# Zeroing only the unfilled rows of a mixture-of-experts buffer, with the router and the experts one attention group earlier

**Profile.** The page is one execution under the profiler, slowest core; times in us unless marked ns, Lnnn a source line. Parts: engine busy times, 40 slices in busy tenths (PEclk is TensorE's granted clock), DMA queues, the critical chain, the costliest instruction groups (busy, mean ns, idle before and its releaser), DMA issues.

```text
span 1151.3 us, 18567 instructions
## 1 busy us (share of the span) xinstructions
PE 1064.2 (92%) x6436; PEld 493.5 (43%) x6436; DVE 846.4 (74%) x1169; ACT 742.2 (64%) x1442; POOL 533.8 (46%) x500
## 2 busy tenths in 40 slices
PE   5998987996999999999997999999999999999975
PEld 4871221221222222222223999999932222222244
DVE  7869877986688888888885555555578888888005
ACT  5860654775577777777774566566577777777930
POOL 2341070064039877776680000000068787887773
PEclk9995888999899999999997999999999999999997
DMA  5639734038211325525322577766686695675556
GB/s 169 163 119 261 221 130 85 2 47 335 47 28 21 48 72 148 147 105 141 110 64 57 179 204 218 215 193 202 186 136 92 144 145 92 90 152 69 75 76 219
DMA packets 138585, 149.96 MB, mean 130 GB/s; under 512 B 31936, under 2 KB 120512, under 8 KB 136448
## 3 DMA queue, kind: packets, MB, share of 16 engines
q1 hardware_dynamic: 110384, 95.36, 32.6%
q0 software_dynamic: 26880, 53.00, 19.9%
q10 hardware_dynamic: 1232, 0.42, 0.1%
HBM read 73.59 MB, written 73.70 MB: 128 GB/s over the span
## 4 chain that ended last, share of the span: by engine, by line
PE 56%; POOL 16%; DVE 12%; DMA 8%; issue 6%; ACT 2%; SPq 0%; POOLq 0%; DVEq 0%; ACTq 0%
PE psum L258 15%; PE psum L1132 13%; POOL XB L614 13%; PE psum L1052 12%; PE psum L1166 12%; DVE qmax L823 6%; DMA ring<-xg 3%; DMA QS<-mrows 3%; PE psum L1208 2%; POOL attn L621 1%; PE psum L1228 1%; POOL attn_lo L626 1%; DMA attn_inv<-inv 1%; DVE stats L780 1%; DVE mparts L937 1%
## 5 line engine op out<-in xcount | busy, mean ns | idle before, releaser
L823 DVE TENSOR_REDUCE qmax<-psum 128x1 f32<-128x1024 f32 x512 | 604.4, 1219 | 113.2 <-PE psum L1052 112.2
L713 ACT ACTIVATE probs<-psum 128x512 f32<-128x512 f32 x1024 | 551.3, 600 | 209.4 <-PE psum L1166 187.3
L1166 PE MATMUL psum<-QS,KS 99*128 99x512 bf16 x1024 | 319.3, 385 | 17.1 <-DMA QS<-mrows 15.1
L614 POOL DMA_INDIRECT XB<-yg,slots x128 | 198.9, 1554 | 288.3 <-DMA yg<-y_sb 240.4
L1052 PE MATMUL psum<-KS,QS 96*128 96x512 bf16 x1024 | 321.7, 397 | 11.4 <-DVE qmax L823 9.6
L1132 PE MATMUL psum<-probs,V 128*32 128x512 f32 x2048 | 275.4, 610 | 3.4 <-ACT probs L713 2.8
L1166 PEld LDWEIGHTS psum<-QS,KS 99*128 99x128 bf16 x1024 | 94.6, 97 | 353.5 <-ACT probs L713 261.5
L1052 PEld LDWEIGHTS psum<-KS,QS 96*128 96x128 bf16 x1024 | 95.9, 99 | 114.0 <-DVE qmax L823 44.6
L600 POOL DMA_INDIRECT xg<-XB,slots x128 | 123.1, 962 | 42.1 <-issue 40.8
L970 DVE TENSOR_TENSOR fx_lo<-psum,fx_hi 128x512 fp32r<-128x512 f32 x72 | 49.8, 692 | 57.9 <-ACT fx_hi L722 57.9
L258 PE MATMUL psum<-w_hi,fx_hi 128*128 x288 | 87.7, 304 | 2.2 <-issue 1.4
(11 more groups left out here) (183 smaller groups left out, 1086.5 us busy)
## 6 DMA issues: line engine op xcount, KB each, us to landing
xg<-ring POOLq DMA_DIRECT2D x16, 1170.0 KB, 11.0
ring<-xg SPq DMA_DIRECT2D x72, 260.0 KB, 3.0
yg<-y_sb SPq DMA_DIRECT2D x72, 256.0 KB, 2.2
QS<-q_parts SPq DMA_DIRECT2D x96, 128.0 KB
XB<-x_in SPq DMA_DIRECT2D x16, 512.0 KB, 5.8
attn_num<-O_sb SPq DMA_DIRECT2D x64, 64.0 KB
num_sb<-attn_num SPq DMA_DIRECT2D x8, 512.0 KB, 5.8
out<-XB SPq DMA_DIRECT2D x8, 512.0 KB, 8.3
```

The source lines that it names most:

```text
L614: pool.indirect_dma_start(XB[:, t, 0:D], None, yg[:, :], bass.IndirectOffsetOnAxis(slots[:, k, t:t + 1], 0), compute_op=ALU.add).then_inc( ...
L713: act.activation(probs[s % 2][:, r, :], banks[bank_of(u, p, n == NGRP - 1)][:, :], ACT.Exp, scale=SCALE).then_inc(exp_done, 1)
L823: dve.tensor_reduce(qmax[:, v:v + 1], psum[:, at:at + 2 * BANK], AX_X, ALU.max).then_inc(mx_read, 1)
L1166: pe.matmul(banks[bank_of(u, p, last_group)], KS[p][0:KROWS + 3, P * kt:P * (kt + 1)], QS[p][0:KROWS + 3, r, BANK * qb:BANK * (qb + 1)], s ...
```

**Starting point.**

| | before |
|---|---|
| time, median of 3 | 1151.38 us (1148.68 to 1152.19) |
| the profiled execution: time, span | 1153.35 us, 1151.3 us |
| TensorE busy | 1064.2 us (92%) |
| VectorE busy | 846.4 us (74%) |
| ScalarE busy | 742.2 us (64%) |
| GpSimd busy | 533.8 us (46%) |
| `xg<-ring` (the zeroing) | 16 transfers of 1170.0 KB |

**Computes.**

```python
xn = _layernorm(x, axis=-1)
q = (xn @ Wq).reshape(B, T, 16, 16)
k, v = ...                                    # 4 groups, each repeated for 4 heads
weights = softmax(einsum('bqhd,bkhd->bhqk', q, k) * SCALE)
attn = einsum('bhqk,bkhd->bqhd', weights, v).reshape(B, T, 256) @ Wo
scores = sigmoid(xf @ router_weight.T)
s_choice = scores + router_bias               # best 2 of 4 expert groups, then best 4 experts
w = scores of the 4 picked / (their sum + 1e-20) * 2.5
for e in range(16):
    y_e = silu(xf @ w_gate[e].T) * (xf @ w_up[e].T) @ w_down[e].T
    out = out + combine[:, e:e + 1] * y_e
x = x + attn + out
```

**Patch.** The zeroing of all of `xg` goes; instead the list of the 2048 rows that no token fills is computed, and 16 indexed transfers write zeros there. The list of the tiles' experts is computed across partitions and goes through a small buffer in memory. The expert weights are loaded and split in four portions, one load per group, and two of the four splits come behind the scatters. The ranking of the experts, the counts and the experts themselves each move one group earlier. The first expert rows are loaded ahead of the last stores of the group before. Two steps on VectorE are written with another operation.

```diff
-    FFN_AT = 9
-    RANK_AT = 4
-    ZR = 9
-    NZ = NTILE // ZR
+    FFN_AT = 8
+    RANK_AT = 3
+    WCH = 4
...
             negmax(0)
-            load_weights()
+            load_weights(0)
             for n in range(FFN_AT):
                 negmax(n + 1)
                 next_loads(n)
                 store_results(n)
-            negmax(FFN_AT + 1)
-            store_results(FFN_AT)
+                if n + 1 < E // WCH:
+                    load_weights(n + 1)
...
-            sp.wait_ge(scattered, 16 * NT * TOPK)
-            sp.wait_ge(wlo_done, 4)
+            sp.wait_ge(scattered, 16 * (E + NT * TOPK))
             for d in range(XGR):
                 load_rows(d)
+            negmax(FFN_AT + 1)
+            store_results(FFN_AT)
...
-            pool.memset(ring[:, :, :, :], 0.0).then_inc(zero_set, 1)
+            pool.memset(ring[:, 0, 0, :], 0.0).then_inc(zero_set, 1)
...
-            def zero(z0, z1):
-                for z in range(z0, z1):
-                    pool.dma_start(xg_z[z], zero_row).then_inc(zeroed, 16)
...
-            zero(0, 4)
...
-            pool.wait_ge(we_loaded, 16 * 3 * E)
-            w_split(2)
-            w_split(3)
-            zero(4, 8)
+            w_split(0)
...
             pool.tensor_copy(per_e[:, 0, :], a[:, NT - 1, :]).then_inc(counts_done, 1)
             pool.wait_ge(counts_done, 1)
-            zero(8, NZ)
...
+            w_split(1)
             pool.wait_ge(ranks_read, 1)
...
-            for q in range(0, NTILE, NT):
-                n = min(NT, NTILE - q)
-                ended = work[0][:, 0:n, :]
...
+            ended, held = work[0][:, 0:2, :], work[1][:, 0:2, :]
...
+            pool.dma_start(tile_row.rearrange("(p c) -> p c", p=P), tile_col[:, :]).then_inc(tiles_stored, 16)
...
+            for e in range(E):
+                pool.indirect_dma_start(xg[:, :], bass.IndirectOffsetOnAxis(pads[:, e:e + 1], 0),
+                                        ring[:, 0, 0, :], None).then_inc(scattered, 16)
+
+            pool.wait_ge(tiles_stored, 16)
+            pool.dma_start(tile_at[:, :], tile_row.rearrange("(a n) -> a n", a=1)[:, 0:NTILE]).then_inc(tiles_done, 16)
...
-            w_split(0)
-            w_split(1)
+            w_split(2)
+            w_split(3)
...
+                    if m == 1:
+                        rank_experts(v)
                     if m == 2:
-                        rank_experts(v)
-                    if m == 3:
                         compare_experts(v)
...
-                dve.tensor_scalar(mparts[:, 0, :], qmax[:, :], -1.0, None, ALU.mult).then_inc(chain, 1)
+                dve.scalar_tensor_tensor(out=mparts[:, 0, :], in0=qmax[:, :], scalar=-1.0, in1=zero32[:, :],
+                                         op0=ALU.mult, op1=ALU.add).then_inc(chain, 1)
...
-                dve.tensor_copy(mparts[:, 1, :], mrest[:, :]).then_inc(chain, 1)
+                dve.tensor_tensor(mparts[:, 1, :], mrest[:, :], zero32[:, :], ALU.add).then_inc(chain, 1)
```

More of the change, by code:

```diff
@@ L85, in build_layer @@
     xg = nc.dram_tensor("xg", [NTILE * P, RW], F32, kind="Internal").ap()
+    tile_row = nc.dram_tensor("tile_row", [2 * P], I32, kind="Internal").ap()
     yg = nc.dram_tensor("yg", [NTILE * P, D], F32, kind="Internal").ap()
@@ L106, in build_layer @@
         slots = sb("slots", [P, TOPK, NT], U32)
+        pads = sb("pads", [P, E], U32)
+        zero32 = sb("zero32", [P, PAIRS], F32)
         wts = sb("wts", [P, TOPK, NT], F32)
-        tile_at = sb("tile_at", [P, NTILE], I32)
+        tile_at = sb("tile_at", [1, NTILE], I32)
+        tile_col = sb("tile_col", [P, 2], I32)
         ring = sb("ring", [P, XGR, 2, RW], F32)
@@ L140, in build_layer @@
         small = sb("small", [P, 4, NT, EG], F32, rt)
-        per_e = sb("per_e", [P, 8, E], F32, rt)
+        per_e = sb("per_e", [P, 12, E], F32, rt)
         before_p = sb("before_p", [P, P], F32, rt)
@@ L172, in build_layer @@
         O_sb = sb("O_sb", [P, QB, BANK], F32)
-        QS_up = [sb(f"QS{p}", [P, REP, SEQ], BF16) for p in range(1, RING)]
+        QS = {p: sb(f"QS{p}", [P, REP, SEQ], BF16) for p in range(RING) if p != FFN_AT % RING}
         bb = ExitStack()
         probs = [sb(f"probs{p}", [P, REP, BANK], F32, bb) for p in range(2)]
-        QS = [sb("QS0", [P, REP, SEQ], BF16, bb)] + QS_up
+        QS[FFN_AT % RING] = sb(f"QS{FFN_AT % RING}", [P, REP, SEQ], BF16, bb)
         bb.close()
@@ L216, in build_layer @@
         pick_step, picks_done, tiles_done = sem("pick_step"), sem("picks_done"), sem("tiles_done")
+        tiles_stored = sem("tiles_stored")
         counts_done, ranks_done, ranks_read = sem("counts_done"), sem("ranks_done"), sem("ranks_read")
-        zero_set, zeroed = sem("zero_set"), sem("zeroed")
-        we_loaded, whi_done, wlo_done = sem("we_loaded"), sem("whi_done"), sem("wlo_done")
+        zero_set = sem("zero_set")
+        whi_done, wlo_done = sem("whi_done"), sem("wlo_done")
+        we_loaded = [sem(f"we_loaded{c}") for c in range(E // WCH)]
         column_set, scattered = sem("column_set"), sem("scattered")
@@ L259, in three @@
             return last
+        W_ORDER = (2, 3, 0, 1)
         NB_EARLY = NB - 1
@@ L317, in store_results, with load_weights @@
                                  O_sb[at + HD:at + HD + 1, :, :]).then_inc(o_stored, 16)
-            def load_weights():
+            def load_weights(c):
                 raw = w_lo[:, :].bitcast(F32).rearrange("p (e w) -> p e w", e=E)
-                for e in range(E):
+                for e in range(WCH * W_ORDER[c], WCH * (W_ORDER[c] + 1)):
                     halves = raw[:, e, 0:2 * KC * I].rearrange("p (k m i) -> p m k i", k=KC, m=2)
-                    sp.dma_start(halves[:, 0, :, :], wg[e].rearrange("(k p) i -> p k i", p=P)).then_inc(we_loaded, 16)
-                    sp.dma_start(halves[:, 1, :, :], wu[e].rearrange("(k p) i -> p k i", p=P)).then_inc(we_loaded, 16)
-                    sp.dma_start(raw[:, e, 2 * KC * I:WE], wd[e]).then_inc(we_loaded, 16)
+                    sp.dma_start(halves[:, 0, :, :], wg[e].rearrange("(k p) i -> p k i", p=P)).then_inc(we_loaded[c], 16)
+                    sp.dma_start(halves[:, 1, :, :], wu[e].rearrange("(k p) i -> p k i", p=P)).then_inc(we_loaded[c], 16)
+                    sp.dma_start(raw[:, e, 2 * KC * I:WE], wd[e]).then_inc(we_loaded[c], 16)
             for n in range(NBLK):
@@ L403, in _ @@
                     next_loads(n)
-                if n == 10:
+                if n == FFN_AT + 1:
                     store_inverses(0, 2, 1)
@@ L407, in _ @@
                     load_attn(1)
-                elif n == 11:
+                elif n == FFN_AT + 2:
                     load_attn(2)
@@ L463, in r_, with w_split @@
                 pool.wait_ge(route, step[0])
-            xg_z = xg.rearrange("(z p r) f -> z p (r f)", p=P, r=ZR)
-            zero_row = ring[:, :, :, :].rearrange("p s i f -> p (s i f)")[:, 0:ZR * RW]
-            pool.wait_ge(zero_set, 2)
-            def zero(z0, z1):
-                for z in range(z0, z1):
-                    pool.dma_start(xg_z[z], zero_row).then_inc(zeroed, 16)
[L473 to L482, removed]
+            def w_split(c):
+                pool.wait_ge(we_loaded[c], 16 * 3 * WCH)
+                for i in range(WCH):
+                    e = WCH * W_ORDER[c] + i
+                    at = slice(WE * e, WE * (e + 1))
+                    raw = w_lo[:, at].bitcast(F32)
+                    pool.tensor_copy(w_hi[:, at], raw).then_inc(whi_done, 1)
+                    pool.wait_ge(whi_done, WCH * c + i + 1)
+                    pool.tensor_tensor(w_lo[:, at], raw, w_hi[:, at].bitcast(F32), ALU.subtract).then_inc(wlo_done, 1)
             pool.wait_ge(scores_done, 1)
@@ L591, in _ @@
-            pool.wait_ge(zeroed, 16 * NZ)
+            ended, held = work[0][:, 0:2, :], work[1][:, 0:2, :]
+            r_(pool.iota(ended, pattern=[[1, 2], [0, E]], base=0, channel_multiplier=2,
+                         allow_small_or_imprecise_dtypes=True))
+            r_(pool.tensor_tensor(ended, ended, upto.unsqueeze(1).broadcast_to([P, 2, E]), ALU.subtract))
+            r_(pool.tensor_scalar(ended, ended, 0.0, None, ALU.is_ge))
+            sum_e(ended, held, cnt[:, 1, 0:2])
+            r_(pool.tensor_scalar(cnt[:, 1, 0:2], cnt[:, 1, 0:2], float(E - 1), float(WE), ALU.min, ALU.mult))
@@ new lines, in _ @@
+            r_(pool.tensor_copy(tile_col[:, :], cnt[:, 1, 0:2]))
+            pool.dma_start(tile_row.rearrange("(p c) -> p c", p=P), tile_col[:, :]).then_inc(tiles_stored, 16)
+            spare_rows, index = per_e[:, 7, :], per_e[:, 8, :]
+            r_(pool.iota(index, pattern=[[0, E]], base=0, channel_multiplier=1, allow_small_or_imprecise_dtypes=True))
+            r_(pool.tensor_scalar(spare_rows, tiles, float(P), None, ALU.mult))
+            r_(pool.tensor_tensor(spare_rows, spare_rows, total, ALU.subtract))
@@ new lines, in _ @@
+            kept = per_e[:, 9, :]
```

(30 more changed lines are left out.)

**Predicted.** The prediction took TensorE as the bound, nearly gapless in attention, with gains only where it stands still: 1151.4 - 25 (zeroing stalls) - 5 (row load) - 12 (tail) = about 1110 us, range 1098 to 1130.

**Outcome.** Faster: a run takes 3.4% less time than it did.

The changed kernel takes 1111.05 us in the median of 4 runs (1110.19 to 1114.03), the kernel before on the same chips 1150.03 us. The ratio is 0.9658, 95% interval 0.9632 to 0.9685: 3.4% faster. The profiled execution spans 1112.0 us against 1151.3.

A forecast was written before the change was run, and what follows sets the result against it.

The forecast's parts named there:

- The stalls behind the zeroing: Two negative-maxima transfers (13.8 and 16.0 us) issued behind zeroing bursts hold attention groups; 25 of 29.8 us come back.
- The ranking on VectorE only moves one group earlier, so its cost stays.: Ranking of the experts on VectorE during attention: moved one group earlier, its cost was forecast unchanged.
- The row load: First expert rows, loaded before the tenth group's stores instead of after: 2.8 us load and issue leave the chain, about 5 us.
- The tail: Last value product to the last image's normalising: experts one group earlier, gathers finish before attention, about 12 us less.
- The router ends in time: GpSimd's router chain, started near 262, ends near 529; nine groups end near 546, leaving some 15 us of slack.

**Why the prediction was right, and where its terms were off.**

The main cause of the 39 us, as measured: TensorE no longer stands still in three places, and its clock no longer falls behind the longest of these stops (it stands 28.9 us less, and its products take 10.4 us less). About 19 us belong to the bursts of zeroing that no longer stand in front of the small transfers which each attention group waits for: with the old kernel's bursts only moved behind those transfers, all bytes kept, the time fell from 1150.10 to 1130.75 us. About 11 to 15 us belong to the experts' place, one group earlier, by which the gathers end ahead of attention: with the experts put back alone the kernel took 1125.64 us in place of 1111.05, VectorE again waited 15.3 us for the last gather, and the end of the run became 10.5 us longer. And 5.7 us belong to the earlier issue of the first expert rows: with that alone put back it took 1116.70 us. The three add up to about 39.6 us when the middle one is taken at 14.6, for 39.0 measured. They were measured from different kernels, the first from the old one and the other two from the changed one, so that this is no proof that nothing else counts.

The forecast was 1110 us; point by point:

- **The stalls behind the zeroing, 25 us.** The mechanism was right, the size too high: "estimated 25 us of the 29.8 come back" took the two transfers' durations (13.8 and 16.0 us) nearly whole. TensorE waited only 15.1 us for them in the old trace (10.2 us the longer), because 6 to 9 us of other products were left to it behind each issue (16.0 less 10.2, 13.8 less 4.9). What came back with the bursts moved alone was 19 us. The 4 us above the waits were not traced to one place; part fits the lower clock behind each wait, which the forecast left out: 0.70 and 0.81 in the old kernel from 175 to 180 and from 180 to 190 us, and 0.68 from 290 to 300, against 1.00 in all three stretches with the bursts moved. On this the Trainium skill, "DMA: Bandwidth & Descriptors", section "Issuing engines are not separate DMA queues", says that transfers started by different engines run on the same 16 engines and interleave. The traces agree as far as a 24 KB transfer of one queue was held for 16.0 us by another queue's burst and took about 3 us without it; by which order the engines chose between the two is not shown.
- **"The ranking on VectorE only moves one group earlier, so its cost stays."** The cost did stay, but the reason given does not hold, and that it came out is luck: one collision was traded for another. In both kernels the first two groups hold the ranking and GpSimd's first weight split. They took 105.5 us in the old kernel with its bursts moved (49.6 and 55.9) and 105.6 in the changed kernel (56.5 and 49.1), so the ranking's group was 9.6 us above a quiet one (46.3) there and 10.2 here. In the old kernel the split held up the end of the first group's maxima: a step that takes 0.18 us in most groups took 3.74 (2.95 with the bursts moved), TensorE paused 3.8 us for it (3.0), and its clock behind the pause was 0.50 from 165 to 170 us (0.74 with the bursts moved). The ranking's own steps were not slowed. In the changed kernel the ranking runs beside the split, and its two-operand steps became up to three times as long (1.95 us for 0.68). This cost could be had back: with the first split moved behind the ranking alone the kernel took 1103.36 us, 7.7 less. In the traces, whose spans differ by 9.6 us, the ranking's group gained 4.2 us (52.3), the second group about 2, because the second split came later too, and the third 3.1, because TensorE's clock did not fall there. The Trainium skill, "SBUF — State Buffer", section "SBUF: two separate sides", says that a VectorE step with two operands in the on-chip memory and a GpSimd step that reads this memory contend for one pair of ports, that whichever comes first holds it for the whole instruction, and that the other waits. The traces agree: in the changed kernel the long steps have two such operands, the reductions from the accumulation banks kept 1.22 us, and no delay exceeds the 1.8 to 1.9 us of one GpSimd subtraction.
- **The row load, about 5 us.** Right: 5.7 us by the run that put it back, 5.5 us by the step in the traces (7.5 to 2.0).
- **The tail, about 12 us.** Right: from the last value product to the end it fell from 46.5 to 35.4 us, 11.1; the reason given, that the gathers end before attention, is shown by the run with the experts put back.
- **The router ends in time, with some 15 us of slack.** Right: it ended 12 us before TensorE needed it. It was tight: with the router left one group later, TensorE stood 32.9 us and the kernel took 1142.27 us.

The forecast had no term for a further 2.9 us between the experts' first turn and the second maxima transfer behind them (254.4 us before, 251.5 after). The old kernel's stop of 7.5 us ahead of the experts was followed by a granted clock of 0.68 (628 to 638 us), and in the changed kernel the clock is 1.00 behind the 2.0 us that are left; but that is not shown to be the cause. With the row loads alone put back the stretch took 252.9 us, and the old kernel with only its bursts moved, which keeps the stop and the lower clock, took 251.7. With the first term 5 us too high and this one missing, the sum came out near; that the forecast lies about 1 us from the measured time is to this extent luck. Of the 20.3 us that were saved ahead of the experts, 2.1 come from attention's first transfer, issued at 112.5 us in place of 114.6; over the profiles of the variants of the changed kernel it was issued between 111.9 and 114.7, so these are not credited to the change.

What stays open: the two VectorE steps that were rewritten were not undone alone, nor were the loading and splitting in four portions. In the old kernel one of the two took 3.74 us beside the split, once in the run, and 0.18 in most groups. In the changed kernel both took 0.19 beside the second split, but the two small steps between and behind them, which were not rewritten, took 0.72 and 1.69. What the rewriting is worth was not measured.

**What to carry to other kernels.**

Before pricing a burst of transfers by its bytes, look at which small transfer is issued just behind it and who waits for that one: here holding two bursts back until the small transfer had landed, for which GpSimd waited 4.5 and 14.1 us, bought 19 us with no byte saved. Price the wait, not the transfer: the gain was nearer to the 15.1 us that the waiting engine stood, with some more for its slower clock behind the pause, than to the 29.8 us that the transfers took. And when a stage is moved earlier, list what runs on the other engines at its new place: the ranking lengthened its group by 6 us beside an idle GpSimd (52.3 for 46.3) and by 10 beside its weight split (56.5).

**What the runs showed of the hardware.**

- A transfer of 24 KB that takes about 3 us took 13.8 and 16.0 us right behind bursts of 4 and 8 transfers of 1170 KB that GpSimd had issued on another queue.
- A VectorE step on two on-chip operands that takes 0.68 us took 1.95 beside GpSimd's subtractions, one of 0.19 took 1.69; a conversion with one operand took 3.74 in place of 0.18 and ended with the 6.7 us subtraction beside it. Reductions from the accumulation banks (1.22 us) did not change.
- Behind like pauses TensorE's granted clock was not always the same. After a pause of 2.27 us (215.17 to 217.44) it was 0.52 over the next 7 us in the changed kernel, near the lower of its two levels (1.2 of 2.4 GHz); after the same pause in the run with the row loads put back it was 1.00. Ahead of the experts TensorE stands 0.96 us in the changed kernel and goes on at 1.00; with the first split moved it stood 0.97 us there, and over the ten microseconds behind the clock was 0.83, with 2.81 us for the first twelve expert products in place of 1.68. Behind the longer stops in the same place, 6.5 to 32.9 us, the clock was low in all four runs that have one: over the ten microseconds behind it 0.58 in the old kernel and with the row loads put back, 0.68 with the bursts moved, 0.59 with the router one group later.
